# Key parts and expert weights sent by SyncE in pieces, maxima that wait for their own heads' keys, and new orders, in a two-layer attention, FFN and mixture-of-experts kernel

**Trace summary.** One profiled execution on the slowest core, in us unless ns is written; L12 is line 12 of the kernel. 1 busy time (PEld: TensorE's weight loads), 2 busy tenths in 40 slices (PEclk: granted clock), 3 DMA queues, 4 the chain that ended last, 5 costly groups with the idle time before them and its releaser, 6 DMA issues.

```text
span 207.6 us, 3929 instructions
## 1 busy us (share of the span) xinstructions
PE 192.6 (93%) x1447; PEld 108.0 (52%) x1454; DVE 144.6 (70%) x222; ACT 141.2 (68%) x262; POOL 65.4 (31%) x91
## 2 busy tenths in 40 slices
...
DMA packets 26227, 16.39 MB, mean 79 GB/s; under 512 B 20064, under 2 KB 21776, under 8 KB 26064
## 3 DMA queue, kind: packets, MB, share of 16 engines
...
q1 hardware_dynamic: 22672, 6.30, 14.3%
...
## 4 chain that ended last, share of the span: by engine, by line
PE 62%; DVE 11%; ACT 8%; DMA 7%; POOL 6%; SPq 3%; issue 2%; DVEq 0%; POOLq 0%; ACTq 0%
PE PS L398 45%; PE OB L398 17%; DVE T L1143 5%; DMA K<-k_rows 4%; ACT P L991 3%; DMA Q<-T 3%; SPq L723 3%; POOL w_con L785 1%; POOL mix_a L783 1%; POOL mix_b L783 1%; DVE prod_t L1248 1%; POOL k_rows L875 1%; POOL K L890 1%; DVE x L1172 1%; DVE k_lo L1093 1%
## 5 line engine op out<-in xcount | busy, mean ns | idle before, releaser
L1143 DVE TENSOR_REDUCE T<-PS 128x4 fp32r<-128x1024 f32 x64 | 76.2, 1218 | 15.4 <-PE PS L398 15.1
L991 ACT ACTIVATE P<-PS 128x512 f32<-128x512 f32 x128 | 67.8, 607 | 14.3 <-PE PS L398 13.6
L398 PE MATMUL OB<-P,V 128*32 128x256 f32 x512 | 33.7, 392 | 0.0
L398 PEld LDWEIGHTS PS<-K,Q 32*128 32x128 f32 x256 | 19.4, 199 | 23.6 <-issue 8.7
L398 PE MATMUL PS<-K,Q 32*128 32x256 f32 x256 | 29.6, 340 | 2.1 <-DMA K<-k_rows 1.6
L398 PE MATMUL PS<-Q,K 32*128 32x256 f32 x256 | 26.4, 323 | 4.0 <-DMA Q<-T 1.6
L398 PEld LDWEIGHTS PS<-Q,K 32*128 32x128 f32 x256 | 16.8, 185 | 15.2 <-ACT P L991 7.7
L851 POOL TENSOR_TENSOR attn<-o_raw,sums 128x512 f32<-128x512 f32 x4 | 5.1, 1276 | 62.2 <-ACT sums L1020 62.2
L1065 ACT ACTIVATE gate_t<-PS 128x512 f32<-128x512 f32 (+1 forms) x18 | 10.3, 596 | 20.3 <-DVE prod_t L1248 18.2
L861 POOL TENSOR_TENSOR hid_t<-spread,prod_t 128x512 f32<-128x512 f32 x6 | 8.0, 1334 | 50.8 <-PE OB L398 42.7
L398 PEld LDWEIGHTS OB<-P,V 128*32 128x32 f32 x512 | 14.3, 111 | 12.0 <-issue 2.0
...
## 6 DMA issues: line engine op xcount, KB each, us to landing
...
K<-k_rows POOLq DMA_DIRECT2D x12, 256.0 KB, 5.0
Q<-T SPq DMA_DIRECT2D x128, 1.0 KB, 2.0
k_rows<-k_hi POOLq DMA_DIRECT2D x6, 256.0 KB, 2.5
...
k_rows<-k_lo POOLq DMA_DIRECT2D x3, 256.0 KB, 2.6
...
```

What stands on the lines that cost most here:

```text
L398: return nc.tensor.matmul(out, lhsT, rhs, start=start, stop=stop)
L991: finish(nc.scalar.activation(P[:, (JOINT * U + j) % (JOINT * PUNITS), :, :].rearrange("p k q -> p (k q)"), PS[:, FILLED["sc", U, j // 2][ ...
L1143: finish(nc.vector.tensor_reduce(T[:, U, 2 * i:2 * i + 2, :], two("max", U, i).rearrange("p j (t s) -> p j t s", t=2), AX.X, ALU.max, nega ...
```

**Timings so far.**

- median of 3 runs: 208.3 us (207.86 to 208.6)
- the profiled execution, its own time: 209.72 us
- its span: 207.6 us
- PE (TensorE matmuls) busy: 192.6 us, 93%
- DVE (VectorE): 144.6 us, 70%
- ACT (ScalarE): 141.2 us, 68%
- POOL (GpSimd): 65.4 us, 31%
- mean granted TensorE clock: 0.969 of full speed
- DMA: 16.39 MB, mean 79 GB/s

**Task.**

```python
x = x + xattn0(layernorm(x), ctx)        # 16 heads of 8 features, softmax, biases, output projection
x = x + butterfly_ffn(layernorm(x))      # 128 -> 512, nine butterfly stages, gelu, nine stages, 512 -> 128
x = x + xattn1(layernorm(x), ctx, ctx)   # as above, with its own weights
x = x + moe(layernorm(x))                # 16 experts of 64, top 4 of a sigmoid router, and a shared expert
...
def xattn(q_in, kv_in, ...):
    q, k, v = split_heads(q_in @ Wq + bq), split_heads(kv_in @ Wk + bk), split_heads(kv_in @ Wv + bv)
    scores = einsum('bhqd,bhkd->bhqk', q, k) / sqrt(8)
    return merge(softmax(scores) @ v) @ Wo + bo
```

**Change tried.** The stores and loads of the key parts and the loads of the expert weights leave GpSimd's order and stand in SyncE's, between the `ld` of the maxima, each as a step of its own: `kst.l.p.r` one part, `kld.l.p.j` one head's rows, `ldg.q` two of the eight expert pairs of `w_gu`, `ldw.q` four of the eight of `w_2`, `lds` the four small ones. `k` high is stored twice as before. Each head of the stack has its own semaphore, and a `max` waits for the two heads that it reads. GpSimd's split of the expert weights waits for `w_gu` alone, the down products for `w_2` alone. The orders of all engines are different ones, with other banks, and some evictions, copies and products are on another engine than before (`kst`/`kld`/`load` apart, GpSimd also has `nmul.1.2` and lacks `nmul.0.2`). The idle-data matmuls are 38 before and 37 after.

```diff
@@ PE_ORDER
-fill.7:0 centre.0:0 centre.1:1 avg.0:2 kproj.0.0:3 kproj.0.1:4 qproj.0.0:5 avg.1:6 ksel.0.0.1:0 ksel.0.1.1:2
-ksel.0.0.3:1 ksel.0.0.0:3 qsel.0.0.0:4 qsel.0.0.2:5 fill.2:6 max.0.0:23 qproj.0.1:6 max.0.1:01 ksel.0.0.2:4
-qsel.0.0.1:5 ksel.0.1.2:2 ksel.0.1.3:3 max.1.0:56 centre.2:4 max.1.1:01 kproj.1.0:3 max.2.0:56 qsel.0.0.3:2
...
+fill.7:0 centre.0:0 kproj.0.0:1 avg.0:2 centre.1:3 kproj.0.1:4 fill.1:5 qproj.0.0:5 avg.1:6 ksel.0.0.0:0
+ksel.0.0.1:2 fill.1:1 qsel.0.0.0:1 qsel.0.0.2:3 fill.1:5 ksel.0.1.1:5 max.0.0:01 ksel.0.0.3:6 qproj.0.1:4
+max.0.1:56 ksel.0.0.2:2 qsel.0.0.1:3 centre.2:0 max.1.0:34 ksel.0.1.3:1 ksel.0.1.2:2 max.1.1:56 kproj.1.0:1
+max.2.0:34 ksel.0.1.0:0 qsel.0.0.3:2 max.2.1:56 kproj.0.2:2 max.3.0:34 avg.2:0 sc.0.0:56 max.3.1:34
+qsel.0.1.0:2 fill.3:0 max.4.0:34 sc.0.1:06 qsel.0.1.1:2 fill.2:5 max.4.1:56 qsel.0.1.2:1 qsel.0.1.3:0
+max.5.0:34 vproj.0:12 max.5.1:56 fill.1:0 sc.1.0:03 qproj.0.2:4 fw.1:5 sc.1.1:36 max.6.0:01 pv.0 max.6.1:23
+sc.2.0:56 fw.2:0 sc.2.1:14 max.7.0:56 pv.1 sc.3.0:23 qsel.0.2.0:4 qsel.0.2.1:0 sc.3.1:56 pv.2 max.7.1:01
+sc.4.0:35 fw.0:6 max.8.0:23 qsel.0.2.2:4 max.8.1:01 sc.4.1:56 pv.3 max.9.0:23 qsel.0.2.3:4 sc.5.0:56 max.9.1:01
+pv.4 sc.5.1:45 max.10.0:23 max.10.1:01 fill.1:5 sc.6.0:56 sc.6.1:23 pv.5 max.11.0:45 max.11.1:01 sc.7.0:26
+fw.3:3 sc.7.1:24 max.12.0:56 pv.6 pv.7 max.12.1:01 sc.8.0:24 fb:3 vproj.1:56 max.13.0:01 sc.8.1:34 out.0.0:2
...
@@ POOL_ORDER, SP_ORDER
 POOL_ORDER = """
-expand kst.0.2 mixdn kld.0.2 kst.1.0 mixup nmul.0.0 kld.1.0 nmul.0.2 kst.1.1 load wsplit kld.1.1 nmul.1.0
-nmul.1.1 hid.0.2 hid.0.3 hid.0.5 hid.0.6 hid.1.3 hid.1.5
+expand mixdn mixup nmul.0.0 nmul.1.0 nmul.1.1 wsplit nmul.1.2 hid.0.1 hid.0.2 hid.0.4 hid.0.6 hid.1.1 hid.1.3
+hid.1.6
 """
 SP_ORDER = """
-ld.1.0 ld.0.0 ld.0.1 ld.1.1 ld.3.0 ld.3.1 ld.2.0 ld.2.1 ld.4.0 ld.5.1 ld.5.0 ld.4.1 ld.6.1 ld.7.0 ld.6.0 ld.7.1
-ld.8.0 ld.10.0 ld.10.1 ld.8.1 ld.11.0 ld.9.0 ld.9.1 ld.13.0 ld.11.1 ld.12.1 ld.12.0 ld.13.1 ld.15.1 ld.14.0
-ld.15.0 ld.14.1 ld.16.0 ld.17.0 ld.16.1 ld.18.0 ld.17.1 ld.18.1 ld.20.1 ld.19.0 ld.19.1 ld.21.0 ld.20.0 ld.22.0
-ld.21.1 ld.23.1 ld.22.1 ld.23.0 ld.24.0 ld.24.1 ld.25.0 ld.25.1 ld.26.1 ld.27.0 ld.26.0 ld.27.1 ld.28.0 ld.29.1
-ld.28.1 ld.29.0 ld.30.0 ld.30.1 ld.31.0 ld.31.1
+ld.0.0 ld.0.1 ld.1.1 ld.1.0 kst.0.2.2 kst.0.2.0 ld.3.0 ld.2.0 kst.0.2.1 ld.2.1 ld.3.1 kld.0.2.3 kld.0.2.0
+ld.4.0 kld.0.2.2 kld.0.2.1 ld.4.1 ld.5.1 ld.6.1 kst.1.0.2 ld.7.0 ld.5.0 ld.7.1 ld.6.0 ld.8.0 ld.8.1 kst.1.0.1
+ld.10.0 ld.9.0 kst.1.0.0 ld.9.1 kld.1.0.3 kld.1.0.1 ld.10.1 kld.1.0.0 kld.1.0.2 ld.12.0 ld.12.1 ldw.1 ld.11.1
+ld.11.0 ldg.3 ld.13.0 ld.13.1 lds ld.14.1 kst.1.1.2 ldg.0 kst.1.1.0 ld.15.0 ld.15.1 ld.14.0 ldw.0 ld.16.0
+kst.1.1.1 kld.1.1.3 kld.1.1.2 ld.17.0 ld.16.1 kld.1.1.1 ld.18.0 ld.19.0 ld.17.1 ld.20.0 ldg.1 ldg.2 ld.19.1
+ld.18.1 kld.1.1.0 ld.21.0 ld.21.1 ld.20.1 ld.22.0 ld.23.0 ld.23.1 ld.22.1 ld.24.0 ld.24.1 ld.25.0 ld.25.1
+ld.26.0 ld.26.1 ld.27.1 ld.27.0 ld.28.0 ld.28.1 ld.29.0 ld.29.1 ld.30.0 ld.30.1 ld.31.0 ld.31.1
 """
@@
-        stack_in = [sem(n) for n in ("q_stack_in", "k_stack_in")]
+        stack_in = [[sem(f"{n}_stack_in{j}") for j in range(JOINT)] for n in "qk"]
...
         def move(kind, l, p):
 
-            return nth(POOL_STEPS, "qld" if kind == 0 else "kld", l, p)
+            kst = "qst" if kind == 0 else "kst"
+            return [s for s in SP_STEPS if s[0] == kst and s[3] == 0].index((kst, l, p, 0)) + 1
...
-        def stacked(eng, kind, l, p, g):
+        def stacked(eng, kind, l, p, g, heads):
 
             if (l, p) in MOVED[kind]:
-                if fresh(eng, stack_in[kind], 64 * move(kind, l, p)):
-                    eng.wait_ge(stack_in[kind], 64 * move(kind, l, p))
+                for j in heads:
+                    if fresh(eng, stack_in[kind][j], 16 * move(kind, l, p)):
+                        eng.wait_ge(stack_in[kind][j], 16 * move(kind, l, p))
             else:
                 after(eng, "qev" if kind == 0 else "kev", l, p, g)
 
...
                 take()
                 for kind in (1, 0):
                     for p in pieces(l, b * SEQ, b * SEQ + SEQ):
-                        stacked(pe, kind, l, p, g)
+                        stacked(pe, kind, l, p, g, (2 * i, 2 * i + 1))
...
                 if e < EPAIRS:
+                    if fresh(pe, w2_in, 2 * 16):
+                        pe.wait_ge(w2_in, 2 * 16)
                     after(pe, "hid", c, e)
...
-            steps = {"ld": turn}
+            def store_part(kind, l, p, r):
+
+                lo, hi = SPANS[l][p]
+                n = move(kind, l, p)
+                low = r == (2 if kind == 0 else 1)
+                after(sp, ("q" if kind == 0 else "k") + ("lo" if low else "hi"), l, p)
+                if n > 1:
+                    for j in range(JOINT):
+                        if fresh(sp, stack_in[kind][j], 16 * (n - 1)):
+                            sp.wait_ge(stack_in[kind][j], 16 * (n - 1))
+                at = slice(0, CH) if kind == 0 else slice(lo, hi)
+                part = ((q_hi, q_lo) if kind == 0 else (k_hi, k_lo))[low]
+                sp.dma_start(part_rows[kind][r + 1], part[:, at].bitcast(f32)).then_inc(parts_out[kind], 16)
+
+            def load_stack(kind, l, p, j):
+
+                lo, hi = SPANS[l][p]
+                n = move(kind, l, p)
+                if fresh(sp, planes_in, 16 * sum(map(bool, MOVED))):
+                    sp.wait_ge(planes_in, 16 * sum(map(bool, MOVED)))
+                if fresh(sp, parts_out[kind], 48 * n):
+                    sp.wait_ge(parts_out[kind], 48 * n)
+                if kind == 0 and l:
+                    if fresh(sp, pv_done, GROUPS * hi // SEQ):
+                        sp.wait_ge(pv_done, GROUPS * hi // SEQ)
+                by_head = part_rows[kind].rearrange("r (d g j) n -> (r d) g j n", g=GROUPS, j=JOINT)
+                sp.dma_start((Q if kind == 0 else K[l])[32 * j:32 * j + 32, :, lo:hi].bitcast(f32), by_head[:, :, j, :])\
+                    .then_inc(stack_in[kind][j], 16)
+
+            def experts_place():
+
+                after(sp, "fwr", 3)
+                after(sp, "fwr", 2)
+
+            def load_gates(q):
+                experts_place()
+                pairs = slice(2 * q, 2 * q + 2)
+                sp.dma_start(w_gu[:, pairs, :, :], gu[:, pairs, :, :]).then_inc(gu_in, 16)
+
+            def load_second(q):
+                experts_place()
+                pairs = slice(4 * q, 4 * q + 4)
+                sp.dma_start(w_2[:, pairs, :], w2p[:, pairs, :]).then_inc(w2_in, 16)
+
+            def load_small():
+                experts_place()
+                for dst, src in ((w_gus[:, :], gus), (w_2s[INTER:D, :], w2s), (w_g[:, :], gwT),
+                                 (gbb[:, :], gate_b.partition_broadcast(D))):
+                    sp.dma_start(dst, src).then_inc(moe_in, 16)
+
+            steps = {"ld": turn, "ldg": load_gates, "ldw": load_second, "lds": load_small,
+                     "qst": lambda *a: store_part(0, *a), "kst": lambda *a: store_part(1, *a),
+                     "qld": lambda *a: load_stack(0, *a), "kld": lambda *a: load_stack(1, *a)}
...
-            def load_experts():
-
-                after(pool, "fwr", 3)
-                after(pool, "fwr", 2)
-                for dst, src in ((w_gu[:, :, :, :], gu), (w_2[:, :, :], w2p),
-                                 (w_gus[:, :], gus), (w_2s[INTER:D, :], w2s),
-                                 (w_g[:, :], gwT),
-                                 (gbb[:, :], gate_b.partition_broadcast(D))):
-                    pool.dma_start(dst, src).then_inc(moe_in, 16)
-
             def split_experts():
 
-                if fresh(pool, moe_in, 6 * 16):
-                    pool.wait_ge(moe_in, 6 * 16)
+                if fresh(pool, gu_in, 4 * 16):
+                    pool.wait_ge(gu_in, 4 * 16)
...
-            def store_parts(kind, l, p):
-
-                lo, hi = SPANS[l][p]
-                n = move(kind, l, p)
-                after(pool, "qlo" if kind == 0 else "klo", l, p)
-                if n > 1:
-                    if fresh(pool, stack_in[kind], 64 * (n - 1)):
-                        pool.wait_ge(stack_in[kind], 64 * (n - 1))
-                at = slice(0, CH) if kind == 0 else slice(lo, hi)
-                high, low = (q_hi, q_lo) if kind == 0 else (k_hi, k_lo)
-                for r, part in enumerate((high, high, low) if kind == 0 else (high, low, high)):
-                    pool.dma_start(part_rows[kind][r + 1], part[:, at].bitcast(f32)).then_inc(parts_out[kind], 16)
-
-            def load_stacks(kind, l, p):
-
-                lo, hi = SPANS[l][p]
-                n = move(kind, l, p)
-                if fresh(pool, planes_in, 16 * sum(map(bool, MOVED))):
-                    pool.wait_ge(planes_in, 16 * sum(map(bool, MOVED)))
-                if fresh(pool, parts_out[kind], 48 * n):
-                    pool.wait_ge(parts_out[kind], 48 * n)
-                if kind == 0 and l:
```

(57 more changed lines are left out.)

42 lines of the change are left out of this document (23 added, 19 removed).

**Outcome.** The kernel now needs 3.0% less time.

The changed kernel takes 201.4 us (median, 201.0 to 205.0) against 208.45 us: a ratio of 0.970, with an interval of 0.964 to 0.976. The profiled execution of the kernel before, at a mean clock of 0.969, is one of its slower ones (17 of the 20 executions beside the experiments had 0.979 to 0.988), so the two spans differ by 8.1 us where the medians differ by 7.0 us.

What follows compares the result with a forecast made beforehand. TensorE was taken to bound the kernel where the change acts, but not evenly. The terms 1.1 + 1.9 + 1.0 - 2.0 gave 2.0 us, of which 1.6 us was booked: 206.7 us, range 203.0 to 210.6 us.

Steps and rivals of the forecast that it cites:

- The keys: Wait for key transfers, 20 to 41 us: TensorE's 2.2 us of idle time there would be halved, a gain of 1.1 us.
- The late maxima: Stretch from 94 to 101 us: maxima would land in 2.0 instead of 4.1 us, gaining TensorE's idle 1.9 us at most.
- The clock: Low granted clock after gaps, costing about 5.1 us: a fifth, 1 us, comes back, as gaps move rather than vanish.
- The queue: SyncE issues 31 more transfers among 128 small ones: a few maxima land 3 us later, costing 1.5 to 2 us.
- a source of new waits: New orders open waits of their own, so of the summed 2.0 us only 1.6 us is booked.
- The strongest way to the slower side: 60 to 110 us: two or three maxima behind pieces, 3 us each exposed, lower clock, about 211 us; slower overall 0.31.

**Why the prediction had the right side and less than a quarter of the gain.**

The forecast was faster by 1.6 us (206.7 us, range 203.0 to 210.6); measured were 201.4 us, 7.0 us faster. The main cause of the gain is that two groups of large transfers no longer come in TensorE's way. The keys of the first layer's later half land at 36.3 us instead of 40.8 us, and the stage up to the first attention output is 3.2 us shorter. The experts' weights are no longer on the way when the second layer's first maxima, transfers of 1 KB that TensorE's next matmuls need, are written, and the stage from the second half's attention output to that half's FFN addition falls from 20.6 to 16.5 us, by 4.1 us. These are the profiled executions, whose spans differ by 8.1 us in all.

- **The keys, booked at 1.1 us, were worth more than 3 us.** This step failed in size. With nothing changed but these transfers on SyncE's queue the kernel took 204.9 us against 208.6, and the first attention output came 3.4 us earlier. The forecast had halved TensorE's idle time of 2.2 us between 20 and 41 us. It fell to 0.5 us; 0.6 us more of idle time went behind the keys, and so did 1.2 us of matmul time, with the low clock there. The low clock alone was not worth that: with more idle matmuls in the wait and the keys as late as before, the output came 0.4 us earlier. What holds TensorE back in that case is not shown. VectorE, which reduces the maxima, is a candidate: it waited 4.9 us for scores to reduce between 25 and 50 us before and 1.7 us with the keys moved. How early these keys land goes with the output in all versions: 40.8 us and 60.2 us before, 38.6 and 57.7 with the new orders and the old transfers, 36.7 and 56.8 with these keys moved alone, 36.3 and 57.0 after. So the new orders bring part of this gain too, as the keys land 2.2 us sooner with them, and the two parts overlap.
- **The late maxima, booked at 1.9 us, were about right.** In the stage from the second half's attention output to that half's FFN addition, with the clock at full speed in both, a kernel that still has the expert load in the way takes 18.3 us with the old orders and 18.5 us with the new ones, and one that hasn't 16.5 us: 1.8 to 2.0 us.
- **The clock, booked at 1.0 us for the whole kernel, was worth 2.3 us in that stage and 2.0 us between the medians.** This step failed. Thirteen more matmuls of idle data, with no transfer moved, brought the clock from 0.83 to 1.00 there and the stage from 20.6 to 18.3 us. The forecast assumed that most of the low clock would move with the gaps. It did not: the half clock, from 99.2 to 106.0 us, stood behind a thin stretch. TensorE had 5.07 us of work in the 7 us from 94 to 101 us, and its longest single wait, of 1.4 us, ended at 98.4 us. With that wait filled the half clock was gone. That isn't a rule: the kernel with the new orders alone has a wait of 1.9 us there and kept the full clock in its profiled execution. The Trainium skill, TensorE: Matmul & The Clock Gate, "What's actually happening", has a gate with a half rate and a full rate, set by how busy the array has been. By that rule, the traces agree: the clock before is 0.50 in every 2 us window from 100 to 106 us and 0.99 or more behind them.
- **The queue, booked at 2.0 us against, cost about 1.1 us, and not where it was feared.** This step failed in size. With all pieces on SyncE's queue but the old orders of arithmetic the kernel took 211.3 us: a maximum behind two pieces of keys landed in 4.6 us, and the two stages after the first attention output grew from 18.2 to 24.4 and from 13.4 to 15.8 us. With the new orders the same stages are 18.3 and 13.1 us, although the maxima issued between 57 and 90 us take 2.6 us to land in the median and up to 4.4 us. That is what the reordering is for. The forecast treated it as a source of new waits and took 0.4 us off for it. The price is paid later: behind two pieces of experts' weights at 104 us a maximum takes 4.0 us, and the stage there lasts 30.5 us against 29.3 us in two kernels with the new orders and without these pieces.
- **The strongest way to the slower side,** maxima caught behind pieces between 60 and 110 us and a time of 211 us, is what the pieces did with the old orders. That these measured 211.3 us (ratio 1.010, 0.996 to 1.024) is close to that figure by luck.

The three gains add up to 3.2 + 1.8 + 2.3 = 7.3 us, and with the queue's 1.1 us against them to 6.2 us, beside 7.0 us between the medians and 8.1 us between the profiled spans. The closeness is partly luck, as it leaves out what the new orders do after the second half's FFN addition. From there to the end the two profiled executions differ by only 0.6 us, made up of larger differences both ways: to the next addition to `x` 31.5 us before and 30.5 after, to the one after it 21.7 and 23.4, from there to the end 42.1 and 40.8. These were not taken apart.

Which part of the expert load's move matters was also tested. Loading all weights by GpSimd again, in the changed kernel, 4.2 us ahead of the second half's attention output, took 201.8 us, the same as in pieces. Loading them in the kernel before at 75 us cleared the old place (16.4 us in that stage, with the key stores ahead of it left where they were) and cost 7.0 us in the stage ahead of it, 212.6 us in all, since a maximum of 1 KB then took 7.4 us to land. It is the time of the load against the maxima that counts, more than its queue or its pieces. The Trainium skill, DMA: Bandwidth & Descriptors, "Issuing engines are not separate DMA queues", states that transfers of all issuing engines run on the same 16 DMA engines and interleave. The traces agree: in the kernel before, maxima issued by SyncE took 4.1 us while GpSimd's expert loads were on the way and up to 7.7 us while its key loads were, where the median is 2.0 us.

What stays open: how much the per-head waits bring by themselves, and how the new orders' part splits among their hundreds of moves; neither was tried.
